# Attention weights asked for at the head of a step, four blocks for rotated keys, another order of the first transfers

### What does this kernel compute?

```python
def _L0_ffn_ref(x, ln_w, ff_ln_w, wq, wk, wv, wo, wg, w1, w3, w2):
    ...
    h = _rms(x, ln_w)
    q = (h @ wq).reshape(B, S, NHEADS, HEAD_DIM)      # 32 heads of 64
    k = (h @ wk).reshape(B, S, KVHEADS, HEAD_DIM)     # 8 heads of 64
    v = (h @ wv).reshape(B, S, KVHEADS, HEAD_DIM)
    q, k = _rope(q, k)
    ...
    scores = jnp.einsum('bqhd,bkhd->bhqk', q, k) / np.float32(np.sqrt(HEAD_DIM))
    scores = jnp.where(causal[None, None], scores, jnp.float32(-1e+30))
    attn = jax.nn.softmax(scores, -1)
    o = jnp.einsum('bhqk,bkhd->bqhd', attn, v).reshape(B, S, NHEADS * HEAD_DIM)
    x = x + o @ wo
    h = _rms(x, ff_ln_w)
    logits = h @ wg
    topv, topi = jax.lax.top_k(logits, TOP_K)
    ...
    a = jax.nn.silu(jnp.einsum('bsd,edh->bseh', h, w1)) * jnp.einsum('bsd,edh->bseh', h, w3)
    y = jnp.einsum('bseh,ehd->bsed', a, w2)
    ...
x = x + _L0_ffn_ref(_L0_cond_ref(x, cond_1024, ...), ...)
```

### Which lines change?

SyncE asks for raw attention weights at the head of its turn of a step, ahead of that step's queries and keys, and for groups 3 and 4 one turn earlier. The second split of the output weights moves from the third to the second step of a group (from group 1 on). The expert loads are moved to other, mostly later, steps. Rotated keys get four blocks in place of two (the second half of `xTs` is used too), and the first transfers are issued in another order.

```diff
@@ -190,7 +190,7 @@
 
                 krc = xa[:, 0, :].rearrange("p (n a s) -> p n a s", n=2, a=2)
                 krs = xa[:, 1, :].rearrange("p (n a s) -> p n a s", n=2, a=2)
-                k_out = xTs[:, 0, :].rearrange("p (n a s) -> p n a s", n=2, a=2)
+                k_out = [xTs[:, j // 2, :].rearrange("p (n a s) -> p n a s", n=2, a=2)[:, j % 2, :, :] for j in range(4)]
                 v_out = [kv_raw[:, n, :, :].rearrange("p (t g) n -> p t (g n)", t=2) for n in range(2)]
 
             exp_w = atmp("exp_w", [P, E, 3, KD, D])
@@ -469,7 +469,7 @@
                 for j in (2 * b, 2 * b + 1):
                     sp.wait_ge(key_add, j + 1)
                     for a in range(2):
-                        sp.dma_start(k_all[b, GH * (j % 2):GH * (j % 2) + GH, a, :, :], k_out[:, j % 2, a, :])\
+                        sp.dma_start(k_all[b, GH * (j % 2):GH * (j % 2) + GH, a, :, :], k_out[j % 4][:, a, :])\
                           .then_inc(key_out[j], 16)
 
             def values_out(b):
@@ -507,17 +507,17 @@
                 sp.dma_start(att_raw[:, :], attw[g]).then_inc(attw_in, 16)
 
             keys_out(0)
+            put_queries(*at(0))
             values_out(0)
-            put_queries(*at(0))
+            keys_out(1)
             load_keys(*at(0))
             get_queries(*at(0))
-            keys_out(1)
             values_out(1)
             put_queries(*at(1))
+            load_raw(1)
+            keys_out(2)
             load_keys(*at(1))
             get_queries(*at(1))
-            load_raw(1)
-            keys_out(2)
             values_out(2)
             keys_out(3)
             values_out(3)
@@ -547,19 +547,19 @@
                 sp.wait_ge(proj_ps, STEPS - HOMES + k + 1)
                 load_slot(k)
 
-            RAW_STEPS = {3: 2, 7: 3, 11: 4, 14: 5, 17: 6, 20: 7}
-            SLOT_STEPS = (4, 5, 6, 8, 9, 10, 12, 13, 15, 16)
+            RAW_STEPS = {3: 2, 6: 3, 10: 4, 14: 5, 17: 6, 20: 7}
+            SLOT_STEPS = (4, 7, 8, 11, 12, 15, 18, 20, 21, 22)
             for n in range(STEPS):
                 if n == 4:
                     sp.wait_ge(hl_set, B)
                     sp.wait_ge(acc_in, 48)
                     sp.wait_ge(rows_in, 16)
+                if n in RAW_STEPS:
+                    load_raw(RAW_STEPS[n])
                 if n + 2 < STEPS:
                     put_queries(*at(n + 2))
                     load_keys(*at(n + 2))
                     get_queries(*at(n + 2))
-                if n in RAW_STEPS:
-                    load_raw(RAW_STEPS[n])
                 if n in SLOT_STEPS:
                     load_slot(RAW_SLOT + 1 + SLOT_STEPS.index(n))
                 if n == LAST[0] + 2:
@@ -1721,10 +1721,11 @@
             def key_rope(j):
                 n = j % 2
                 pool.wait_ge(key_mul, j + 1)
-                if j >= 2:
-                    pool.wait_ge(key_out[j - 2], 32)
-                pool.tensor_tensor(k_out[:, n, 0, :], krc[:, n, 0, :], krs[:, n, 1, :], ALU.subtract)
-                pool.tensor_tensor(k_out[:, n, 1, :], krc[:, n, 1, :], krs[:, n, 0, :], ALU.add).then_inc(key_add, 1)
+                if j >= 4:
+                    pool.wait_ge(key_out[j - 4], 32)
+                out = k_out[j % 4]
+                pool.tensor_tensor(out[:, 0, :], krc[:, n, 0, :], krs[:, n, 1, :], ALU.subtract)
+                pool.tensor_tensor(out[:, 1, :], krc[:, n, 1, :], krs[:, n, 0, :], ALU.add).then_inc(key_add, 1)
 
             def normalise(i, g, b, c, p):
                 pool.wait_ge(inv_set, 2 * i + p + 1)
@@ -1758,7 +1759,7 @@
                         split_proj_lo(g + 1) if g else split_proj_hi(1)
                     elif c == 1 and g == 0:
                         split_proj_lo(1)
-                    elif c == 2:
+                    elif c == (1 if g else 2):
                         split_out_hi(g + 1)
                         split_out_lo(g + 1)
                     elif c == 3:
```

### What did one profiled run look like?

One profiled execution on the slowest core, in us unless ns is written; L12 is line 12 of the kernel. 1 busy time (PEld: TensorE's weight loads), 2 busy tenths in 40 slices (PEclk: granted clock), 3 DMA queues, 4 the chain that ended last, 5 costly groups with the idle time before them and its releaser, 6 DMA issues.

```text
span 607.2 us, 10537 instructions
## 1 busy us (share of the span) xinstructions
PE 504.7 (83%) x3236; PEld 363.0 (60%) x3237; DVE 287.8 (47%) x773; ACT 269.1 (44%) x888; POOL 337.8 (56%) x377
## 2 busy tenths in 40 slices
PE   2798288799699696969889997996897999999970
PEld 2597166577477474757667775774554666556540
DVE  7764136435355253534535565766363333333331
ACT  6532245446356363545546664563352333333320
POOL 3644455456446465646457453334546878887871
PEclk9899678979899699998979998897698999999995
DMA  9824432235345253432322345321314555555558
GB/s 292 137 91 121 163 114 73 92 121 188 97 137 174 94 177 102 164 117 71 114 61 85 89 146 183 99 88 56 94 35 72 91 82 84 83 89 82 84 66 225
DMA packets 58097, 68.79 MB, mean 113 GB/s; under 512 B 13906, under 2 KB 52436, under 8 KB 58036
## 3 DMA queue, kind: packets, MB, share of 16 engines
q1 hardware_dynamic: 47940, 54.45, 29.5%
q0 software_dynamic: 9024, 12.71, 13.2%
q10 hardware_dynamic: 1088, 1.05, 0.5%
HBM read 45.01 MB, written 24.24 MB: 114 GB/s over the span
## 4 chain that ended last, share of the span: by engine, by line
PE 56%; issue 12%; POOL 9%; DVE 9%; DMA 8%; ACT 4%; SPq 1%; POOLq 0%; ACTq 0%; DVEq 0%
PE psum L922 12%; PE psum L708 6%; PE psum L601 6%; PE psum L720 6%; PE psum L944 5%; PE psum L735 5%; PE psum L602 5%; PE psum L603 5%; POOL prob L1734 4%; DMA acc<-o_sb,token 3%; DMA q_part<-rot 2%; ACT prob L1062 2%; PE psum L701 2%; PE psum L907 2%; DVE nmax L1301 1%
## 5 line engine op out<-in xcount | busy, mean ns | idle before, releaser
L1062 ACT ACTIVATE prob<-psum,nmax 128x128 f32<-128x128 f32 (+1 forms) x256 | 104.3, 419 | 112.2 <-DVE nmax L1301 112.2
L1734 POOL TENSOR_TENSOR prob<-prob,rinv 128x256 f32<-128x256 f32 (+1 forms) x128 | 103.0, 828 | 51.1 <-DVE rinv L1308 51.1
L1301 DVE TENSOR_REDUCE nmax<-psum 128x2 f32<-128x256 f32 (+1 forms) x128 | 65.4, 553 | 73.7 <-PE psum L708 72.7
L720 PE MATMUL psum<-sm,prob 128*128 128x128 f32 x384 | 60.8, 299 | 46.0 <-POOL prob L1734 46.0
L922 PE MATMUL psum<-exp_w,xtT 128*128 x188 | 93.5, 621 | 1.2 <-ACT xtT L1159 1.0
L1802 POOL DMA_INDIRECT acc<-o_sb,token x47 | 73.9, 1573 | 18.6 <-issue 8.1
L720 PEld LDWEIGHTS psum<-sm,prob 128*128 128x128 f32 x384 | 47.3, 153 | 53.0 <-POOL prob L1734 48.5
L1070 ACT ACTIVATE pT<-psum 128x768 f32<-128x768 f32 x64 | 52.2, 816 | 56.0 <-PE psum L720 56.0
L708 PE MATMUL psum<-kT,qT 64*128 64x128 f32 (+1 forms) x512 | 65.7, 379 | 0.0
L1718 POOL TENSOR_TENSOR rot<-rc,rs_ 128x256 f32<-128x256 f32 x32 | 23.2, 726 | 70.9 <-DVE rs_ L1276 62.3
L735 PE MATMUL psum<-pT,v_sb 128*64 128x256 f32 (+1 forms) x512 | 56.9, 344 | 2.8 <-DVE oT_lo L1312 2.8
(11 more groups left out here) (209 smaller groups left out, 1050.9 us busy)
## 6 DMA issues: line engine op xcount, KB each, us to landing
exp_w<-in_expw SPq DMA_DIRECT2D x16, 768.0 KB, 5.4
q_part<-rot SPq DMA_DIRECT2D x64, 128.0 KB
qT<-q_part SPq DMA_DIRECT2D x32, 256.0 KB, 3.7
att_raw<-in_attw SPq DMA_DIRECT2D x8, 640.0 KB, 5.1
kT<-k_all SPq DMA_DIRECT2D x32, 128.0 KB
k_all<-xTs SPq DMA_DIRECT2D x16, 128.0 KB
v_all<-kv_raw SPq DMA_DIRECT2D x4, 512.0 KB, 6.9
v_sb<-v_all SPq DMA_DIRECT2D x32, 64.0 KB, 7.6
```

The costliest lines, as they stand in the source:

```text
L720: mm = pe.transpose(psum[:, PT_BANK + h, blk * P:(blk + 1) * P], prob[:, p, h, blk * P:(blk + 1) * P], ident)
L1062: ins = act.activation(prob[:, p, h, keys], psum[:, score_bank(i, p, h), keys], ACT.Exp, bias=nmax[:, p, t, h:h + 1], accum_out=rsum[:, p, ...
L1301: ins = dve.tensor_reduce(nmax[:, p, t, :], psum[:, score_banks(i, p), t * P:t * P + (t + 1) * P], X, ALU.max, negate=True)
L1734: ins = pool.tensor_tensor(pr, pr, rinv[:, p, t, :, None].to_broadcast([P, 2, w]), ALU.mult)
```

### What were the times without the change?

| | before |
|---|---|
| time, median of 3 runs | 604.46 us (601.56 to 606.62) |
| the profiled execution: its time, its span | 609.23 us, 607.2 us |
| PE busy | 504.7 us (83%) |
| POOL busy | 337.8 us (56%) |
| DVE busy | 287.8 us (47%) |
| ACT busy | 269.1 us (44%) |
| mean granted clock of TensorE | 0.903 |

### Did it help?

Run time went down by 5.9%.

The changed kernel takes 567.53 us (median, 565.06 to 569.85) against 603.01 us (599.0 to 606.62) for the kernel before in the same comparison. The ratio is 0.9413, 95% interval 0.9338 to 0.9488: 5.9% faster, 35.5 us. The forecast of 554 us was 13.5 us too low; the time lies inside the range of 545 to 572.

A forecast was written before the change was run, and what follows sets the result against it. TensorE was taken to set the pace in the attention steps, except at six places where POOL waits for raw weights. Gains of 45 + 6 = 51 us off 604.5 gave 554 us, range 545 to 572.

The forecast's parts named there:

- the load has enough time at the head of the turn: Attention steps: weights asked for first have 6.2 us for a 5.1 us transfer; POOL's wait falls to 1 us or less.
- the worth of a place: Each of six group changes where POOL waits for raw weights costs 8.3 us; about 49 in all, 45 expected back.
- TensorE's slow restart: Attention steps: TensorE restarts slowly after POOL's wait for raw weights, counted with that wait in 8.3 us per group change.
- the prologue: Before the steps: rotations of keys hang 7.94 us on a full block; four blocks were counted as 6 us saved.
- the queries' way through memory: Prologue: the transfer of queries may take over as the limit, so 6 us was counted from the 7.94.
- the way to a slower kernel: Early weight and shifted expert loads delay queries and keys, 8 us each place, ending about 606 us; slower by over 1%: 0.02.
- its two terms: 45 us from the six waits for raw weights in the attention steps and 6 us from the rotations of keys before them.

### Why the direction and the mechanism were right and the gain too large

**The main cause.** The kernel got faster because SyncE asks for a group's raw attention weights before it serves the queries and keys of the same turn, so that POOL no longer waits for them at six places while the probabilities that TensorE needs next stand behind that wait. POOL's wait for these weights was 44.4 us before and is not there after the change. Two runs isolate it: with this one move made in the kernel before, the time was 571.1 us against 605.55 (34.5 us less, the wait 5.5 us); with it alone undone in the changed kernel, the time rose from 567.53 to 590.68 us and POOL waited 28.6 us again, at the four loads that are needed in the same step. The shifted split of the output weights and the earlier turns of two loads were in no run changed alone.

**Right: the load has enough time at the head of the turn.** The forecast set 5.1 us of transfer against 6.2 us until the weights are needed. At the place that was read in detail, SyncE asks for the weights 0.03 us after POOL's last use of the old ones, they take 4.8 us, and POOL's first use of the new ones comes 6.16 us after that last use, with no wait. Before, SyncE had asked 8.8 us after the buffer came free, held at the fetch of the queries until their own write had landed; the forecast said some 7, but its own rows give 13.7 - 5.1 = 8.6. The margin is thin: with an expert load asked for 0.5 us ahead, the weights took 6.5 to 7.7 us. The two loads asked for one turn earlier need no place at the head: they showed no wait when it was undone.

**Wrong: the worth of a place.** The forecast took 8.3 us for each, by subtracting three undisturbed steps (25.7 us) from three measured ones (34.03 us), and put the whole difference down to the wait and to a slow restart of TensorE. It expected 45 us from six places (six times 8.3 is 50; it wrote 49). POOL's starts of the rotations of queries mark the pace; the same three steps, from the rotation for step 14 to that for step 17, took 27.56 us after the change. So this place gave 34.03 - 27.56 = 6.47 us, and the six together 38.1.

- The rest of the 8.3 us, 10.45 - 8.56 = 1.89 us, has another cause, which the change left alone: TensorE waits for the low part of the new group's query weights, which POOL splits a step after the high part. From the rotation for step 14 to that for 15 it was 10.83 us before and still 10.45 after. With that split moved one step forward it was 8.56, and the kernel took 558.34 us, 9.2 less.
- Nearly all of the 6.47 us is POOL's wait less its slack. POOL idles 1.46 us for its next rotation when it isn't late. A wait of 7.51 us uses that up first and delays the rotation by 7.51 - 1.46 = 6.05 us. For all six waits this gives 44.4 - 6 x 1.46 = 35.6 us of the 38.1.

**Partly right: TensorE's slow restart.** After a wait the clock is low: between 118 and 126 us, with TensorE idle for 4.63 us at the first of the six, the granted clock was 0.68 of full speed, a mean of the levels 1.2 and 2.4 GHz, and six transposes took 1.54 us where they take 0.82 some 6 us later. Over the whole attention stretch it was 0.91 before and 1.00 after.

```profile
122.19 1.54 PE L720 MATMUL psum<-sm,prob 128*128 128x128 f32 x6 [4.63 <-POOL prob L1734]
...
128.13 0.82 PE L720 MATMUL psum<-sm,prob 128*128 128x128 f32 x6
```

The Trainium skill says the same on its page "TensorE: Matmul & The Clock Gate", Part 1: the clock has two levels, falls to the low one when the engine idles, and activity releases it; this trace agrees. But the restart adds less than the forecast had it do. It would show in the step behind a wait. At the two early places that step took 10.52 and 9.74 us before against 8.55 after, so 2.0 and 1.2 us more; at the four later ones, where the step is long anyhow for the low part, it took from 1.0 us less to 0.4 us more. The six together are 2.6 us. That the low clock is what made the two early steps longer fits the slower matmuls but is not isolated by a run.

**Wrong: the prologue.** The forecast took 6 us from the 7.94 us that the rotation of keys hung on a full block, and named the risk itself: the queries' way through memory. That is what came. The first use of the new order was 8.5 us early (rotation for step 2), but SyncE issued the transfers of the prologue nearly one behind the other until 78 us and came to the third queries at 71.91 us, though they had been rotated by 65.4. POOL then waited for them, since its next rotation writes the same buffer. SyncE's timeline in the changed kernel, issue start and length of each:

```profile
65.50 4.50 SPq L472 DMA_DIRECT2D k_all<-xTs  x4
70.04 1.82 SPq L477 DMA_DIRECT2D v_all<-kv_raw  x1
71.91 1.98 SPq L496 DMA_DIRECT2D q_part<-rot  x2
```

And POOL's, behind it:

```profile
63.98 0.72 POOL L1718 TENSOR_TENSOR rot<-rc,rs_ 128x256 f32<-128x256 f32 x1 [8.45 <-DVE rs_ L1276]
...
81.55 0.72 POOL L1718 TENSOR_TENSOR rot<-rc,rs_ 128x256 f32<-128x256 f32 x1 [11.87 <-DMA q_part<-rot]
```

The lead was 1.9 us there and 1.5 at step 5. With the prologue's part alone the kernel took 603.75 us against 605.55. Sending just the third queries earlier didn't help (569.0 us against the changed kernel's 567.53): the wait moved on to TensorE, 4.88 us for the same queries, which SyncE asked back behind the same keys and values. That the row of transfers as a whole is the limit is what these two runs point to; no run shortened it.

**Not seen: the way to a slower kernel.** The forecast's strongest case against itself was that early weight loads would make queries late by as much as was saved. POOL's waits for queries were 12.6 us in all, 11.9 of them in the prologue, so in the steps next to nothing. The mechanism exists on a small scale: with the expert loads put back in their old steps, POOL waited 17.5 us for queries outside the prologue, and the kernel took 571.13 us.

**The sum.** 38.1 us from the steps and 1.5 from the prologue make 39.6 us in the profiled executions, against 51 forecast. The medians differ by 35.5 us, with an interval of 31 to 40 (the bounds of the ratio times 603). The last 4 us are within the spread of single executions: the kernel before ranged from 597.94 to 609.45 us in the later comparisons, and its profiled one, at 609.23, is a long one. Measured against the steps of the kernel with the prologue's part alone, which are those of before, the steps gave 34.9 us. That the time still fell inside the stated range owes more to the width of the range than to its two terms, both of which were too large.

### What carries over to other kernels?

When one engine issues all transfers in program order, look for a load whose buffer came free long before it was asked for; put it ahead of the waits in that turn, and check that the time from "buffer free" to "first use" exceeds its time to land. To price a wait, don't subtract undisturbed steps from a stretch that holds other events: take the wait, subtract the waiting engine's usual slack, and look what TensorE waits for in the long steps beside it, since that part stays. A wait removed from a row of back-to-back transfers can come back one transfer later, as it did twice in this prologue.

### What did the runs show of the hardware that was not expected?

- Issuing a transfer took SyncE longer in the crowded prologue: `kT` mostly took 0.54 to 0.55 us to issue in the steps, and 1.90 us at 59.62 us in the changed kernel's prologue; four writes of keys took 4.50 us. From 39.15 to 78.37 us its issues fill 37.8 of 39.2 us, so the issuing engine may itself be a limit there; no run separates that from the transfers in flight.
- A load asked for right behind another lands later. In the steps of the two kernels that ask for an expert's weights 0.5 us ahead of `att_raw` at four places (the one with the place in the turn alone changed, and the one with the expert loads in their old steps), those eight loads took 6.5 to 7.7 us to land and the other four 4.1 to 5.5 us. In the changed kernel, which has no such pair, all six took 4.6 to 5.5 us. The Trainium skill says on its page "DMA: Bandwidth & Descriptors", section "Queues, rings and completion order", that each DMA engine consumes the descriptors of a ring in ring order; an expert load issued just ahead would delay the weights by that rule, and these times agree with it, but no run here isolates that order from a sharing of the bandwidth.
